# Cross attention with three probability buffers, and turning and weighing each a step later

## What was changed

The probabilities, their maxima, sums and inverses get three buffers instead of two. The probabilities of a pair are turned two steps behind its scores (one before), weighed three behind (two before) and projected four behind (three before), so the loops have one more step. On TensorE the turning comes ahead of the weighing. On ScalarE the cast of the turned probabilities comes ahead of the cast of the heads; on VectorE the low part of the heads stays first and the low part of the turned probabilities stays between the two masks. The residual of the last batch is added after pair 3 instead of after pair 2.

```diff
-        probs = sb("probs", [P, 2, 2, ST, S])
+        probs = sb("probs", [P, 3, 2, ST, S])
...
@@ vector: add_mask
-                    if g >= 2:
-                        dve.wait_ge(turned_done, g - 1)
+                    if g >= 3:
+                        dve.wait_ge(turned_done, g - 2)
...
@@ vector: order of a step
-            for g in range(STEPS + 3):
+            for g in range(STEPS + 4):
                 i, j = g // PAIRS, g % PAIRS
-                if 0 <= g - 3:
-                    heads_low(g - 3)
+                if 0 <= g - 4:
+                    heads_low(g - 4)
                 if g < STEPS:
                     add_mask(g, 0)
-                if 0 <= g - 2 < STEPS:
-                    turned_low(g - 2)
+                if 0 <= g - 3 < STEPS:
+                    turned_low(g - 3)
                 if g < STEPS:
                     add_mask(g, 1)
...
-                if j == 2 and i > 0:
+                if j == 3 and i > 0:
                     add_residual(i - 1)
@@ scalar: order of a step
-            for g in range(STEPS + 3):
+            for g in range(STEPS + 4):
                 i, j = g // PAIRS, g % PAIRS
-                if 0 <= g - 3:
-                    heads_high_part(g - 3)
-                if 0 <= g - 2 < STEPS:
-                    turned_high_part(g - 2)
+                if 0 <= g - 3 < STEPS:
+                    turned_high_part(g - 3)
+                if 0 <= g - 4:
+                    heads_high_part(g - 4)
@@ tensor: order of a step
-            for g in range(STEPS + 3):
+            for g in range(STEPS + 4):
                 if g < STEPS:
                     scores(g)
                 if g + 2 < STEPS:
                     project_qk(g + 2)
-                if g >= 3:
-                    project_out(g - 3)
+                if g >= 4:
+                    project_out(g - 4)
...
                 if 0 <= g - 2 < STEPS:
-                    weigh_values(g - 2)
-                if 0 <= g - 1 < STEPS:
-                    turn_probs(g - 1)
+                    turn_probs(g - 2)
+                if 0 <= g - 3 < STEPS:
+                    weigh_values(g - 3)
```

More of the change, by code:

```diff
@@ L159, in phase_cross_attention @@
         v_sb = sb("v", [P, 2, 2, ST, H * DH], F16)
-        probs = sb("probs", [P, 2, 2, ST, S])
-        neg_max = sb("neg_max", [P, 2, 2, ST])
-        row_sum = sb("row_sum", [P, 2, 2 * ST])
-        inv_sum = sb("inv_sum", [P, 2, 2 * ST])
+        probs = sb("probs", [P, 3, 2, ST, S])
+        neg_max = sb("neg_max", [P, 3, 2, ST])
+        row_sum = sb("row_sum", [P, 3, 2 * ST])
+        inv_sum = sb("inv_sum", [P, 3, 2 * ST])
         probsT = sb("probsT", [P, 2, 2, 2, ST, S], F16)
@@ L324, in normalise_probs @@
                     for qt in range(ST):
-                        step = nc.gpsimd.tensor_scalar(probs[:, g % 2, k, qt, :], probs[:, g % 2, k, qt, :],
-                                                       inv_sum[:, g % 2, k * ST + qt:k * ST + qt + 1], 1.0,
+                        step = nc.gpsimd.tensor_scalar(probs[:, g % 3, k, qt, :], probs[:, g % 3, k, qt, :],
+                                                       inv_sum[:, g % 3, k * ST + qt:k * ST + qt + 1], 1.0,
                                                        ALU.mult, ALU.mult)
@@ L376, in add_mask @@
                         dve.wait_ge(mask_loaded[i % 2], 16 * (i // 2) + 16)
-                    if g >= 2:
-                        dve.wait_ge(turned_done, g - 1)
+                    if g >= 3:
+                        dve.wait_ge(turned_done, g - 2)
                 for qt in range(ST):
                     step = nc.vector.tensor_tensor_reduce(
-                        out=probs[:, g % 2, k, qt, :], in0=score[k][:, qt * S:(qt + 1) * S],
+                        out=probs[:, g % 3, k, qt, :], in0=score[k][:, qt * S:(qt + 1) * S],
                         in1=mask_sb[:, i % 2, qt, :], scale=-1.0, scalar=3.0e38, op0=ALU.add, op1=ALU.min,
-                        accum_out=neg_max[:, g % 2, k, qt:qt + 1])
+                        accum_out=neg_max[:, g % 3, k, qt:qt + 1])
                 step.then_inc(masked, 1)
@@ L387, in invert_sums @@
                 dve.wait_ge(exp_done, 2 * g + 2)
-                nc.vector.reciprocal(inv_sum[:, g % 2, :], row_sum[:, g % 2, :]).then_inc(sum_inverted, 1)
+                nc.vector.reciprocal(inv_sum[:, g % 3, :], row_sum[:, g % 3, :]).then_inc(sum_inverted, 1)
             def turned_low(g):
@@ L488, in exponent @@
                 for qt in range(ST):
-                    step = nc.scalar.activation(probs[:, g % 2, k, qt, :], probs[:, g % 2, k, qt, :], ACT.Exp,
-                                                bias=neg_max[:, g % 2, k, qt:qt + 1], scale=-1.0,
-                                                accum_out=row_sum[:, g % 2, k * ST + qt:k * ST + qt + 1])
+                    step = nc.scalar.activation(probs[:, g % 3, k, qt, :], probs[:, g % 3, k, qt, :], ACT.Exp,
+                                                bias=neg_max[:, g % 3, k, qt:qt + 1], scale=-1.0,
+                                                accum_out=row_sum[:, g % 3, k * ST + qt:k * ST + qt + 1])
                 step.then_inc(exp_done, 1)
@@ L604, in turn_probs @@
                             at = (2 * k + kt) * S + qt * P
-                            mm = nc.tensor.transpose(turned[:, at:at + P], probs[:, g % 2, k, qt, kt * P:(kt + 1) * P],
+                            mm = nc.tensor.transpose(turned[:, at:at + P], probs[:, g % 3, k, qt, kt * P:(kt + 1) * P],
                                                      t.ident[:])
```

## What the kernel has to compute

```python
qh, kh, vh = proj_heads(q, Wq), proj_heads(k, Wk), proj_heads(v, Wv)   # 16 heads of 64
scores = jnp.einsum('bhqd,bhkd->bhqk', qh, kh) + attn_mask
probs = jax.nn.softmax(scores, axis=-1)
ctx = jnp.einsum('bhqk,bhkd->bhqd', probs, vh)
ctx = ctx.transpose(0, 2, 1, 3).reshape(b, s, -1)
return jnp.einsum('bse,de->bsd', ctx, Wo)
```

## Where the time went without the edit

| | |
|---|---|
| median of 3 runs | 2935.55 us (2934.56 to 2937.22) |
| profiled execution | 2934.92 us, span 2933.1 us |
| mean granted TensorE clock | 0.991 |
| busy over the span | PE 95%, PEld 68%, DVE 86%, ACT 53%, POOL 48% |
| busy in 100 to 650 us | PE 532.9, PEld 390.7, DVE 450.0, ACT 431.9, POOL 224.2 us of 550 |

### Profiler output for the unedited kernel

The page is one execution under the profiler, slowest core; times in us unless marked ns, Lnnn a source line. Parts: engine busy times, 40 slices in busy tenths (PEclk is TensorE's granted clock), DMA queues, the critical chain, the costliest instruction groups (busy, mean ns, idle before and its releaser), DMA issues. The chain is left out here.

```text
span 2933.1 us, 61334 instructions
## 1 busy us (share of the span) xinstructions
PE 2789.0 (95%) x23617; PEld 1986.1 (68%) x23617; DVE 2523.1 (86%) x4174; ACT 1560.3 (53%) x3741; POOL 1406.4 (48%) x1537
## 2 busy tenths in 40 slices
PE   7999999999599999999999999998999999999998
PEld 5777777776355555555555555554888888888887
DVE  7888888888699999999999999996887887888876
ACT  6787777777244454545445545454343343443433
POOL 2443444444267777777777777776022221222222
PEclk9999999999899999999999999999999999999999
DMA  3111111110111111111111111116988787887882
GB/s 116 48 36 50 55 36 48 47 45 29 38 48 46 46 50 48 45 49 48 45 48 44 42 42 46 44 37 173 221 195 193 186 197 180 196 201 172 204 201 56
DMA packets 111266, 267.57 MB, mean 91 GB/s; under 512 B 18176, under 2 KB 63872, under 8 KB 94592
## 3 DMA queue, kind: packets, MB, share of 16 engines
q1 hardware_dynamic: 110976, 263.66, 35.5%
HBM read 211.16 MB, written 35.65 MB: 84 GB/s over the span
## 5 line engine op out<-in xcount | busy, mean ns | idle before, releaser
L111 PE MATMUL b_shared<-expert_weights,inputT 128*128 128x512 f16 (+1 forms) x3264 | 737.0, 374 | 38.1 <-DVE b_mixed L1117 28.7
L111 PE MATMUL c_acc<-output_weights,c_scaled 128*128 128x256 f16 x4096 | 680.5, 274 | 0.0
L111 PEld LDWEIGHTS b_shared<-expert_weights,inputT 128*128 128x128 f16 x3264 | 304.5, 98 | 391.2 <-DVE b_mixed L1117 50.0
L111 PE MATMUL c_acc<-expert_weights,c_scaled 128*128 128x256 f16 x2048 | 560.4, 274 | 4.6 <-DVE c_scaled L1663 4.6
L1775 ACT CAST c_scaled<-c_gated 128x1024 f16<-128x1024 f32 x256 | 259.1, 1012 | 501.4 <-DVE c_gated L1656 288.5
L1270 ACT ACTIVATE b_probs<-b_pair,b_neg_max 128x256 f32<-128x256 f32 x512 | 240.2, 479 | 484.8 <-DVE b_neg_max L1124 484.8
L325 POOL TENSOR_SCALAR a_probs<-a_probs,a_inv_sum 128x256 f32<-128x256 f32 x512 | 258.0, 524 | 436.8 <-DVE a_inv_sum L388 436.8
L951 POOL TENSOR_TENSOR b_partial<-b_mixed 128x512 f32<-128x512 f32 x256 | 351.6, 1374 | 191.9 <-DVE b_mixed L1117 177.9
L111 PEld LDWEIGHTS c_acc<-output_weights,c_scaled 128*128 128x128 f16 x4096 | 402.2, 98 | 49.4 <-issue 0.3
L1663 DVE TENSOR_TENSOR c_scaled<-c_gated,c_scaled 128x1024 f16<-128x1024 f32 x256 | 312.1, 1219 | 99.7 <-ACT c_scaled L1775 95.4
L1117 DVE TENSOR_TENSOR b_mixed<-b_shared,b_gate 128x512 f32<-128x512 f32 x512 | 347.4, 679 | 6.1 <-PE b_shared L111 5.9
(11 more groups left out here) (139 smaller groups left out, 5065.8 us busy)
## 6 DMA issues: line engine op xcount, KB each, us to landing
expert_weights<-gateT_scratch SPq DMA_DIRECT2D x256, 512.0 KB, 11.8
b_crossed<-b_plain SPq DMA_DIRECT2D x512, 32.0 KB, 1.9
headsT_scratch<-b_headsT SPq DMA_DIRECT2D x64, 256.0 KB, 2.8
expert_weights<-headsT_scratch SPq DMA_DIRECT2D x32, 512.0 KB, 11.5
a_raw_next<-in_b_weights SPq DMA_DIRECT2D x16, 656.0 KB, 4.0
b_raw_next<-in_c_wo SPq DMA_DIRECT2D x16, 512.0 KB, 4.0
a_x_in<-in_x SPq DMA_DIRECT2D x16, 256.0 KB, 2.9
a_ctx_raw<-in_ctxT SPq DMA_DIRECT2D x16, 256.0 KB, 4.2
```

The source lines that it names most:

```text
L111: mm = nc.tensor.matmul(out, lhs(a), rhs(b), start=(first and n == 0), stop=(last and n == len(PASSES) - 1))
```

## Timing with the edit

Slower: a run takes 2.0% more time than it did.

The changed kernel takes 2994.85 us (median of 4 runs, 2993.06 to 3000.16) against 2936.39 us before (4 runs, 2934.56 to 2941.15): ratio 1.0200, 95% interval 1.0182 to 1.0217. It is slower by 58 us, and the profiled execution has a span of 2993.1 us.

The account below looks back on a forecast made before the run. A loop of ScalarE and VectorE, not TensorE, was taken to bound the cross attention; 3.6 us per batch, 56 us over some 15.5 batches, plus about 1 us of draining gave 2992 us, range 2975 to 3004.

Parts of the forecast that it names:

- the draining at the end of the phase: End of the cross attention: one more draining step from the longer pipeline, about 1 us.
- a loop of ScalarE and VectorE: Cross attention: ScalarE's exponentials and heads cast, then VectorE's parts and masks, set the pace; eight pairs take 44.6 us.
- What the swap costs: ScalarE's turned cast ahead of heads cast: 0.9 us at pairs 1 and 2, about 0.6 at pairs 0 and 5.
- The 0.6 at the start of pair 0: Start of pair 0: the swapped cast adds 0.6 us, as that step waited a little for scores.
- Behind pairs 5 and 6: After pairs 5 and 6: the cast adds nothing, hidden by VectorE's statistics and normalising.
- What moving the residual costs: Residual (0.74 us) moved into the step with the weight split: -0.1 us in the step left, +0.7 in the one entered.
- The sum: Cross attention: 3.6 us per batch, 56 us over some 15.5 batches, plus about 1 us for one more draining step.
- What the third buffer and the lag gain: Third buffer, later turning and weighing: relax only what TensorE and GpSimd owe, which the loop doesn't wait for.
- the way to the other side: Loop has slack, TensorE's wait limits: up to 22 us go, time about 2914 us; chance of faster 0.04.

## Afterwards

### Why the prediction was right

The main cause is ScalarE's order, shown from both sides. With the two casts of ScalarE put back alone (heads cast first, cast of the turned probabilities second), the changed kernel took 2941.5 us instead of 2994.9; with these two casts swapped alone, the kernel before took 2992.2 us instead of 2937.0. Some 53 to 55 us of the slowdown of 58 us are a 1 us cast that went from a place where it ran in the shadow of VectorE's work to a place where VectorE waits for what comes after it. One small term, the draining at the end of the phase, was mis-sized; it stands under the sum.

- **What bounds the stage.** The prediction said: not TensorE, though it is busy for 532.9 of 550 us, but a loop of ScalarE and VectorE. That held. The loop is: second exponentials (ScalarE), heads cast (ScalarE), heads low part and first mask (VectorE), turned low part, second mask (VectorE), second exponentials again. VectorE is busy for 450.0 and ScalarE for 431.9 of those 550 us, so neither is full; each waits for the other once or twice in each step (ScalarE 197 times for VectorE's maxima, VectorE 98 times for ScalarE's exponentials, in 99 steps). The Trainium skill, page "Perfetto Trace Analysis", section "Identifying the Most-Contended Engine", warns that the busy share of matmuls is no good measure of how close TensorE is to its limit; the trace of the kernel before agrees, since with TensorE busy for 532.9 of 550 us VectorE waited only 2.4 us for its scores. The same section advises to take the engine with the highest occupancy, and TensorE by its weight loads. Here that names VectorE (450.0 us, against 390.7 us of weight loads and 431.9 us of ScalarE), which is only half of the loop.

- **What the swap costs.** The prediction put up to 0.9 us into each step where the cast isn't hidden: 0.9 at the start of pairs 1 and 2, 0.6 at that of pair 0 and 0.6 at that of pair 5. Measured as lengths of the steps that end there: +0.92 and +0.90, +0.62 and +0.57 us. The 0.6 at the start of pair 0 was reasoned from VectorE's small wait for scores there, and it needs TensorE's new order too: with the casts swapped alone in the kernel before, the same step grew by 0.87 us, as ScalarE's cast then starts 0.24 us later behind the last exponential, when TensorE's turning has ended. The changed kernel has no such delay, and the prediction didn't say so. Behind pairs 5 and 6, where VectorE computes statistics and normalises, it was to add nothing, and +0.01 and 0.00 us were measured. In the trace the cast holds 0.89 us of ScalarE and VectorE's idle time in front of the heads part grows from 1.26 to 2.17 us where nothing covers it.

- **What moving the residual costs.** The prediction: -0.1 us in pair 2's step, +0.7 in pair 3's, already full with the weight split. Measured: -0.08 and +0.67 us. The move is not dear in itself. With ScalarE's and TensorE's old orders put back in the changed kernel, pair 2's step falls by 0.66 us and pair 3's grows by 0.66, and the kernel takes 2935.7 us, no different from before. Only together with the swapped casts does the room in pair 2's step go to the cast. And with VectorE's split of the next weights moved one step earlier in the changed kernel, out of the residual's step, 7 us came back (2987.6 us instead of 2994.9).

- **The sum.** Per batch 3.6 us were predicted and 48.24 - 44.63 = 3.61 measured. Over the phase 57 us were predicted, 56 in the batches and 1 for one more draining step, and the next stage starts 59.4 us later. Followed by VectorE's first mask of each batch, the loss splits so: the first batch gained 0.8 us, since VectorE's first turned low part (at 31.84 us before, 39.73 after) left its third step, which is 1.8 us shorter; the fourteen batches behind it lost 3.61 us each, 50.5 us; the last batch, which has no statistics and normalising that could hide the cast, lost 5.3 us; and the draining lost 4.3 us. So the batches were right in sum, 55 us, and the draining was mis-sized, at 1 us where it measured 4.3. VectorE's timelines show it, the kernel before first, from the last pair's first mask to the first instruction of the next stage, 18.4 and 22.7 us:

```profile
730.81 0.42 DVE L380 CUSTOM_DVE_ANT_0 a_probs<-a_score,a_mask 128x256 f32<-128x256 f32 x1 [0.20 <-PE a_score L121]
...
749.22 0.69 DVE L1084 TENSOR_TENSOR b_turned<-b_shared,b_cos 128x512 f32<-128x512 f32 x1 [4.59 <-DMA b_sin<-in_rope_sin]
```

```profile
785.96 0.42 DVE L380 CUSTOM_DVE_ANT_0 a_probs<-a_score,a_mask 128x256 f32<-128x256 f32 x1
...
808.62 0.69 DVE L1084 TENSOR_TENSOR b_turned<-b_shared,b_cos 128x512 f32<-128x512 f32 x1 [4.49 <-DMA b_sin<-in_rope_sin]
```

- **What the third buffer and the lag gain.** The prediction gave them no gain, since what they relax (TensorE and GpSimd) isn't in the loop. With only the buffer, the lag and the residual's place kept, the kernel takes 2935.7 us, a ratio to before of 0.9996 (interval 0.9986 to 1.0005), and a batch 44.62 us. The draining costs 4.2 us there too and the first batch gives 2.0 us of it back, so the next stage starts 2.6 us later (751.8 us); in the kernel's time that doesn't stand out from the spread of the runs. That also speaks against the way to the other side that was named, that TensorE's wait of 16.8 us is the limit and up to 22 us go: the step more of lag took 3.0 us off TensorE's wait in front of the weighing (13.8 us are left) and nothing off a batch.

- **What stays open.** In the kernel with ScalarE's old order, TensorE's turning ahead of its weighing costs 5.8 us between medians (2941.5 against 2935.7 us) and the prediction had no term for it. ScalarE's new wait for the heads explains about 1 us by the step lengths, and longer draining 1.3 us more; where the rest arises wasn't found.

One expectation behind the prediction failed. Moving VectorE's weight split in the changed kernel from pair 3's step to pair 7's was to give 15 us and gave none (2994.7 us). The freed step did fall by 1.45 us and pair 7's grew by only 0.33 us, but the context load stands behind a weight load that waits for the split in SyncE's program, and ScalarE then stood idle until the context had landed, once a batch, 10.6 us in 550 us. The sum of the loop was right, and its edge was drawn too tightly: the loads belonged to it as soon as they were late.

### What to carry to other kernels

Where no engine is full, look for two engines whose waits name each other, write down the loop that they close, and add up one turn of it; here that sum gave the change of each of the eight steps of a batch to 0.1 us, ahead of any run. In this loop the order of two casts on one engine mattered more than a buffer or a step of lag: what others wait for goes first, long work that has a shadow goes second. The filling and draining of a longer pipeline are a term of their own, and here the draining was four times what was put down for it. Before moving a piece of work to a freer place, check which semaphore it raises and what stands in order behind that wait, down to the DMA queue.

### What the runs showed of the hardware

Consecutive instructions of ScalarE and of VectorE overlap by about 0.1 us in the records: ScalarE's turned cast is 0.99 us long and the heads cast begins 0.89 us after its start (321.79 to 322.68), and VectorE's heads part is 0.42 us long and the mask begins 0.35 us after its start (323.08 to 323.43). A sum of a loop made of durations would be too long by that at every piece; one made of differences of start times was not.
